# Vision tower kernel on one core: transfers cut into other sizes, stores moved to other steps, one step moved

### Which function is being tuned?

```python
# 32 images of 64 x 64 x 3; four layers of a Fourier operator with 32 channels
h = concat([grid, x]) @ P_w + P_b
for i in range(4):
    h_ft = rfft2(h)
    out_modes = einsum('bixy,ioxy->boxy', h_ft[:, :, :16, :16], w_c[i])
    spec = irfft2(out_modes, s=(64, 64))
    conv = conv2d_3x3(h, conv_w[i], 'SAME') + conv_b[i]
    h = leaky(spec + conv)
h = (leaky(h @ Q1_w + Q1_b) @ Q2_w + Q2_b)[..., 0]
h = h + attention(layernorm(h))          # small tail
h = h + mixture_ffn(layernorm(h))        # small tail
```

### What was edited?

Five things change. All halo loads are of 32 partitions (132 KB each, 16 a pair, where there were 8 of that size, one of 528 KB and two of 264 KB), copy 0 first, and copy 1 has a semaphore of its own that `convolve_columns` waits for. The store of a pair is cut into four pieces of 32 partitions; in the first layer they follow the two transposes of the pair just stored, later they follow steps of the next pair on TensorE (first row round, second row round, forward rows, two of its accumulators done). The weights come in 16 pieces of 256 KB, spread over pairs 2 to 13, where there were 4 of 1024 KB at pairs 2 to 5; the negation of a quarter of them waits for that quarter, and the mix of a later layer waits for all the negations. The masks of the tail come in 8 pieces of half the size. In `pair`, `rows_forward(T + 1)` stands behind both row rounds and no longer between them.

```diff
@@ -156,6 +156,7 @@
         s_x = sem("s_x")
         s_store = [sem("s_store0"), sem("s_store1")]
         s_halo = [sem("s_halo0"), sem("s_halo1")]
+        s_side = [sem("s_side0"), sem("s_side1")]
         s_xt = sem("s_xt")
         s_fx = sem("s_fx")
         s_ft = sem("s_ft")
@@ -313,6 +314,7 @@
 
         block = ctx.enter_context(nc.Block())
         NEGATED = 8
+        PIECES = 16
 
         def reached(eng, which, n):
 
@@ -360,7 +362,7 @@
 
         def halo_loads(T):
 
-            return 176 * ((T - PAIRS) // 2 + 1)
+            return 128 * ((T - PAIRS) // 2 + 1)
 
 
         @block.sync
@@ -374,7 +376,7 @@
                         sp.dma_start(dst, src).then_inc(s_const, 16)
 
             def load_weights(l, q):
-                n = GROUPS // 4
+                n = GROUPS // PIECES
                 sp.dma_start(wspec[:, n * q:n * q + n], spec_d[l, :, n * q:n * q + n]).then_inc(s_w, 16)
 
             def load_columns(p):
@@ -383,28 +385,27 @@
             def load_halo(T):
                 l, p = place(T)
                 k, src = T % 2, T - PAIRS
-                sp.wait_ge(s_store[src % 2], 16 * (src // 2 + 1))
+                sp.wait_ge(s_store[src % 2], 64 * (src // 2 + 1))
                 if src >= 2:
                     sp.wait_ge(s_acc, 4 * (T - 2) + 4)
+                n = 2 * UNIT
                 for h in range(2):
-                    to, of = TOP + 2 * UNIT * h, 2 * UNIT * h
-                    n = 2 * UNIT
+                    to, of = TOP + n * h, n * h
                     for f in range(4):
                         g = 32 * (2 * (f % 2) + (f // 2 ^ h))
                         sp.dma_start(halo[32 * f:32 * f + 32, k, 0, to:to + n],
                                      x_d[p, g:g + 32, of:of + n]).then_inc(s_halo[k], 16)
-                    if h == 0:
-                        sp.dma_start(halo[:, k, 1, to:to + n], x_d[p, :, of:of + n]).then_inc(s_halo[k], 16)
-                    for f in range(2):
-                        if h == 1:
-                            g = 64 * (1 - f)
-                            sp.dma_start(halo[64 * f:64 * f + 64, k, 1, to:to + n],
-                                         x_d[p, g:g + 64, of:of + n]).then_inc(s_halo[k], 16)
+                for h in range(2):
+                    to, of = TOP + n * h, n * h
+                    for f in range(4):
+                        g = 32 * (f ^ 2 * h)
+                        sp.dma_start(halo[32 * f:32 * f + 32, k, 1, to:to + n],
+                                     x_d[p, g:g + 32, of:of + n]).then_inc(s_side[k], 16)
 
             for k in range(2):
                 sp.dma_start(xcol[XCOL:96, k], fixed_d).then_inc(s_xcol[k], 16)
             load_columns(0)
-            for q in range(4):
+            for q in range(PIECES):
                 load_weights(0, q)
             load_columns(1)
             for dst, src in ((q1w[:], q1w_d), (q1b[:], q1b_d), (q2w[:], q2w_d), (q2b[:], q2b_d),
@@ -420,15 +421,16 @@
                     sp.wait_ge(s_mix, 4 * l + 4)
                 for p in range(2, PAIRS):
                     T = l * PAIRS + p
-                    if l < NL - 1 and p < 6:
-                        load_weights(l + 1, p - 2)
+                    for q in range(PIECES):
+                        if l < NL - 1 and p == 2 + 3 * q // 4:
+                            load_weights(l + 1, q)
                     if l == 0:
                         sp.wait_ge(s_acc, 4 * (T - 2) + 4)
                         load_columns(p)
                     else:
                         load_halo(T)
-                    if l == NL - 1 and 3 <= p < 7:
-                        b = slice(8 * (p - 3), 8 * (p - 3) + 8)
+                    if l == NL - 1 and 3 <= p < 11:
+                        b = slice(4 * (p - 3), 4 * (p - 3) + 4)
                         sp.wait_ge(s_mix, 4 * NL)
                         sp.dma_start(lq[64:128, b].rearrange("p b e s -> p (b e s)"), onehot_d[:, b]).then_inc(t_mask, 16)
                         sp.dma_start(kr[64:128, b].rearrange("p b n t -> p (b n t)"), causal_d[:, b]).then_inc(t_mask, 16)
@@ -453,9 +455,20 @@
             nc.gpsimd.memset(halo[:, :, :, TOP + PLANE:HALO], 0.0).then_inc(s_zero, 1)
 
             def store(X):
+                P = X + 1
                 pool.wait_ge(s_x, 4 * X + 4)
-                pool.dma_start(x_d[X % PAIRS], x_now[:, X % 2].rearrange("p i j -> p (i j)")
-                               ).then_inc(s_store[X % 2], 16)
+                for i in range(4):
+                    if P < PAIRS:
+                        pool.wait_ge(s_xt, 2 * P + 2 + min(i, 2))
+                    elif i == 2:
+                        pool.wait_ge(s_fx, P + 2)
+                    elif i == 3:
+                        pool.wait_ge(s_acc, 4 * P + 2)
+                    else:
+                        pool.wait_ge(s_seg, 2 * (P - PAIRS) + 1 + i)
+                    g = slice(32 * i, 32 * i + 32)
+                    pool.dma_start(x_d[X % PAIRS, g], x_now[g, X % 2].rearrange("p i j -> p (i j)")
+                                   ).then_inc(s_store[X % 2], 16)
 
             def store_h(p):
                 k = p % 2
@@ -487,7 +500,7 @@
             nc.gpsimd.memset(resid[:], 0.0).then_inc(t_zero2, 1)
             for k in range(2):
                 pool.wait_ge(s_hst[k], (PAIRS // 2) * 4 * 16)
-                pool.wait_ge(s_store[k], (NL - 1) * (PAIRS // 2) * 16)
+                pool.wait_ge(s_store[k], (NL - 1) * (PAIRS // 2) * 64)
 
 
         @block.tensor
@@ -554,7 +567,7 @@
                     pe.wait_ge(s_spec, l * PAIRS + 2)
                     pe.wait_ge(s_spec_dve, 2 * l)
                 for c in range(4):
-                    pe.wait_ge(s_neg, NEGATED * l + 2 * c + 2)
+                    pe.wait_ge(s_neg, 2 * c + 2 if l == 0 else NEGATED * (l + 1))
                     reached(pe, s_zt, 4 * l + c - 1 if c >= 2 else 0)
                     for fb in range(2):
                         for k1 in range(8):
@@ -625,6 +638,7 @@
 
                 l, p = place(T)
                 pe.wait_ge(s_seg, 2 * (T - PAIRS) + 2)
+                pe.wait_ge(s_side[T % 2], halo_loads(T))
                 for r in range(2):
                     for f in range(2):
                         for h in range(2):
@@ -770,8 +784,8 @@
                 for part in range(4):
                     spectral(T, part)
                 convolve_rows(T, 0)
+                convolve_rows(T, 1)
                 rows_forward(T + 1)
-                convolve_rows(T, 1)
                 convolve_columns(T, 0)
                 convolve_columns(T, 1)
                 if p < LAST:
@@ -855,7 +869,7 @@
             def scores(i):
 
                 if i == 0:
-                    pe.wait_ge(t_mask, 128)
+                    pe.wait_ge(t_mask, 256)
                 if i % 8 == 0:
                     pe.wait_ge(t_qd, 2 * (i // 8) + 2)
                     pe.wait_ge(t_kd, i // 8 + 1)
@@ -1037,7 +1051,7 @@
                 act.wait_ge(s_acc, evicted(T, u))
                 if u == 0:
                     if T < (NL - 1) * PAIRS + 2:
-                        reached(act, s_store[k], 16 * (T // 2))
+                        reached(act, s_store[k], 64 * (T // 2))
                         act.wait_ge(s_xt, 2 * T + 2)
                     else:
                         act.wait_ge(s_h1, 4 * (p - 1))
@@ -1233,10 +1247,12 @@
 
             def negate(l, *pieces):
 
-                dve.wait_ge(s_w, 64 * (l + 1))
                 for piece in pieces:
                     c, ql = piece // 2, piece % 2
-                    half = wspec[64 * ql + 32:64 * ql + 64].rearrange("p (k c n) a o -> p k c n a o", c=4, n=4)[:, :, c, :, 0, :]
+                    dve.wait_ge(s_w, 16 * PIECES * l + (16 * PIECES if l == 0 else 4 * PIECES * (c + 1)))
+                    half = wspec[64 * ql + 32:64 * ql + 64, 32 * c:32 * c + 32, 0, :]
+                    if l == 0:
+                        half = wspec[64 * ql + 32:64 * ql + 64].rearrange("p (k c n) a o -> p k c n a o", c=4, n=4)[:, :, c, :, 0, :]
                     vec.tensor_scalar(half, half, -1.0, None, ALU.mult).then_inc(s_neg, 1)
 
             def turn_modes(l, c):
```

### Where does the old version spend its time?

One profiled execution on the slowest core, in us unless ns is written; L12 is line 12 of the kernel. 1 busy time (PEld: TensorE's weight loads), 2 busy tenths in 40 slices (PEclk: granted clock), 3 DMA queues, 4 the chain that ended last, 5 costly groups with the idle time before them and its releaser, 6 DMA issues.

```text
span 1200.2 us, 47936 instructions
## 1 busy us (share of the span) xinstructions
PE 1079.8 (90%) x22416; PEld 554.9 (46%) x22416; DVE 609.3 (51%) x564; ACT 460.3 (38%) x889; POOL 84.0 (7%) x154
## 2 busy tenths in 40 slices
PE   4789998889999999998989998999899999899965
PEld 2445554634444443643545444544343443366722
DVE  5778897535455555553545556211132223277743
ACT  2246654122333333132323334133344345466423
POOL 2000000000000000000000000011212012110000
PEclk8999998999999999999999999999999999899986
DMA  9385558298776767586777777288454453000000
GB/s 315 127 267 171 151 165 254 73 256 251 220 218 198 222 211 216 154 269 189 229 210 218 218 221 218 76 205 209 104 149 120 109 149 80 5 6 1 2 1 18
DMA packets 51286, 194.26 MB, mean 162 GB/s; under 512 B 15024, under 2 KB 15792, under 8 KB 41136
## 3 DMA queue, kind: packets, MB, share of 16 engines
q1 hardware_dynamic: 41104, 138.23, 42.7%
q0 software_dynamic: 9984, 52.97, 12.2%
HBM read 138.19 MB, written 52.95 MB: 159 GB/s over the span
## 4 chain that ended last, share of the span: by engine, by line
PE 80%; issue 7%; DVE 7%; ACT 3%; DMA 1%; SPq 1%; DVEq 0%; ACTq 0%
PE psum L620 16%; PE psum L606 13%; PE psum L651 10%; PE psum L633 7%; PE psum L578 5%; PE psum L513 4%; PE psum L591 4%; PE psum L526 4%; PE psum L669 3%; PE psum L563 2%; PE psum L865 2%; PE psum L677 1%; DVE xt L1223 1%; DVE ft L1230 1%; DVE spec L1342 1%
## 5 line engine op out<-in xcount | busy, mean ns | idle before, releaser
L1044 ACT ACTIVATE x_now<-psum,conv_bias 128x512 f32<-128x512 f32 x256 | 155.5, 692 | 378.1 <-PE psum L633 295.8
L1253 DVE STREAM_TRANSPOSE vt<-psum 128x1024 f32<-128x1024 f32 x64 | 126.4, 1975 | 291.2 <-PE psum L578 291.2
L620 PE MATMUL psum<-halo,conv 64*32 64x512 f32 x3072 | 209.5, 606 | 21.6 <-issue 21.6
L1223 DVE STREAM_TRANSPOSE xt<-x_now 128x1024 f32<-128x1024 f32 x100 | 202.8, 2067 | 19.6 <-ACT x_now L1044 13.0
L606 PE MATMUL psum<-halo,conv 128*128 128x512 f32 x384 | 178.0, 605 | 2.6 <-DMA halo<-activations 1.9
L1230 DVE STREAM_TRANSPOSE ft<-psum 128x1024 f32<-128x1024 f32 x50 | 99.5, 1991 | 158.0 <-PE psum L513 158.0
L334 ACT ACTIVATE spec<-psum 32x128 f32<-32x128 f32 x372 | 143.8, 387 | 91.1 <-PE psum L526 87.3
L651 PEld LDWEIGHTS psum<-dft,vt 64*64 64x64 f32 x8192 | 126.1, 135 | 52.9 <-issue 52.7
L651 PE MATMUL psum<-dft,vt 64*64 64x64 f32 x8192 | 135.4, 220 | 5.1 <-issue 5.0
L620 PEld LDWEIGHTS psum<-halo,conv 64*32 64x32 f32 x3072 | 59.3, 108 | 130.3 <-issue 127.3
L606 PEld LDWEIGHTS psum<-halo,conv 128*128 128x128 f32 x384 | 68.5, 188 | 85.4 <-issue 76.8
(11 more groups left out here) (150 smaller groups left out, 786.7 us busy)
## 6 DMA issues: line engine op xcount, KB each, us to landing
activations<-x_now POOLq DMA_DIRECT2D x48, 1056.0 KB, 6.4
halo<-activations SPq DMA_DIRECT2D x384, 132.0 KB, 4.6
halo<-activations SPq DMA_DIRECT2D x48, 528.0 KB, 6.7
halo<-activations SPq DMA_DIRECT2D x96, 264.0 KB, 6.5
wspec<-in_spec SPq DMA_DIRECT2D x16, 1024.0 KB, 9.6
xcol<-in_xcol SPq DMA_DIRECT2D x16, 384.0 KB, 4.6
x_now<-in_ser SPq DMA_DIRECT2D x2, 1056.0 KB, 7.0
spec<-in_onehot SPq DMA_DIRECT2D x4, 512.0 KB, 9.0
```

The lines of the kernel that those rows point to most:

```text
L620: z = mm(acc[u][g:g + 32, :], weight[64 * f:64 * f + 64, s, :], window(T, 0, f, u, di, dj), start=False, stop=False, skip_group_check=True)
L1044: copy(x_now[:, k, 16 * u:16 * u + 16, 0:G], acc[u].rearrange("p (i j) -> p i j", j=G), ACT.Prelu, bias=conv_bias[:, l:l + 1], alpha=SLOPE ...
L1223: vec.transpose(xt[:, 32 * m:32 * m + 32, :], x_now[:, n % 2, :, 0:G].rearrange("p (i m) j -> p m j i", m=2)[:, m]).then_inc(s_xt, 1)
L1253: vec.transpose(vt[:, k].rearrange("p h r o -> p (h r) o").rearrange("p y o -> p o y"), backed.rearrange("p a b -> p (a b)").rearrange("p ...
```

### How long did it take before?

| | before |
|---|---|
| time, median of 2 runs | 1221.62 us (1218.56 to 1224.67) |
| profiled execution: its own time | 1201.96 us |
| its span | 1200.2 us |
| PE busy | 1079.8 us (90%) |
| DVE busy | 609.3 us (51%) |
| ACT busy | 460.3 us (38%) |
| mean granted TensorE clock | 0.968 of full speed |
| DMA, mean over the span | 162 GB/s; the queue of the loads 42.7% of the 16 engines' time, that of the stores 12.2% |
| instruction queue q8 | 176 packets, 2.88 MB |

### What did the forecast say?

The prediction took TensorE to bound the kernel where the change acts. From 1221.6 us it subtracted 26 us of gaps won back, nothing for the forward rows, giving 1195.6, said as 1196 us, range 1164 to 1226.

### What happened to the run time?

Faster: a run takes 5.5% less time than it did.

The changed kernel took 1141.17 us (median of 11 runs, 1139.29 to 1148.81), the kernel before, run beside it, 1212.71 us (median of 10, 1200.70 to 1224.94). The ratio is 0.9448, 95% interval 0.9412 to 0.9484: faster by 5.5%, about 70 us. The times of the kernel before spread over 24 us, those of the changed one over less than 10.

A forecast was written before the change was run, and what follows sets the result against it.

The forecast's parts named there:

- TensorE bounds the inner layers: In the inner layers a pair is a nearly closed chain of TensorE's matmuls, 14.29 us between centre convolutions.
- unexplained gaps: Stops of TensorE without a wait in the profile; 15 at the row rounds, 21.6 us together, costing about 52 us.
- late instruction blocks: Assumed at TensorE's gaps: its instructions are fetched through the same busy DMA engines and come late.
- which transfers do the harm: At the gap at 510.41: a burst of halo, 1056 KB store and 1024 KB weight piece within 7 us.
- buys nothing directly: In the inner layers, earlier halo arrival or a semaphore for its column copy gains nothing directly; the same matmuls remain.
- half of the 52 us back: At the row rounds, spread stores and weights break bursts and win 26 us; not all, since DMA stays busy.
- the pool of gaps: Row-round gaps of 21.6 us, scaled by 4.46 to 1.85 from one pair, cost about 52 us.
- The start of the sum: The time of the whole kernel before from which the gain was subtracted: 1221.6 us.
- moving the forward rows: Between the row rounds: worth nothing, as transpose waits are four, 10.2 us in one in the start; costs nothing either.
- The other side: Four stores and sixteen loads a pair add eight gaps of 4.46 us, 36 us: 1257 us; slower by over 2%: 0.08.

### Why was the prediction wrong?

The main cause of the outcome: three loads a pair of 528 and 264 KB were cut into pieces of 132 KB, and TensorE stands still less for late blocks of instructions (42.8 us of gaps before, 23.4 us with this part alone, 14.5 us in the changed kernel). With this part alone in the kernel before, the time fell from 1214.4 to 1170.4 us; with those three loads large again in the changed kernel, it rose from 1141.2 to 1181.6 us. The stores at steps of the next pair account for most of the rest (1158.4 us with the pieces issued at once), then the place of the forward rows (1153.0 us with them put back).

**Right: TensorE bounds the inner layers, and the gain lies in its unexplained gaps.** They fell from 42.8 to 14.5 us in sum, 28.3 us, and the slow matmuls around them went too. TensorE's busy time fell by 24.9 us, of which the new order explains 30 pairs x 0.28 = 8.4 us by estimate, so 16.5 us are left for matmuls that ran slower around late blocks. Gaps and slow matmuls together are 44.8 of the 60.9 us between the spans. The lower clock is about half of the 16.5 us: the mean granted clock was 0.968 over 1200.2 us before and 0.974 over 1139.3 us after, which is 38.4 and 29.6 us lost, 8.8 us less. The other 8 us or so, by difference, were lost at full clock. That late instruction blocks make the gaps was an assumption in the prediction. It is borne out: each of 150 gaps in eight traces ends 2.2 to 3.4 us after a packet of the instruction queue began.

**Wrong: which transfers do the harm.** This is the step that failed. The prediction blamed stores and weights that fall together with the loads, and put the change of the halo loads at nothing ("buys nothing directly"), as nothing waits for a halo. That is true, but the size of the halo loads decides how late the instructions come. The large halo loads were worth 40 us: with them put back in the changed kernel it took 1181.3 us. The rest of the change, in which the prediction had seen the gain, was worth 33 us then (1214.1 us for the kernel before), near the 26 us that it expected. Weights in 1024 KB pieces again took 1145.3 us, no measurable difference. The trace before had a hint: the gaps at 370.58, 510.41, 562.99 and 608.36 us all came within 5 us of the issue of the two 264 KB loads, and only the second had a weight piece near. It was no more than a hint, since a whole store had also been issued 6.8 to 8.5 us before each of them.

**Wrong: "I expect half of the 52 us back", because the DMA engines stay busy.** The engines did stay busy (44.8% and 16.4% of their time by the two queues, against 42.7% and 12.2% before), and 28.3 of the 42.8 us of gaps went all the same. The time was 1141 us where 1196 was said, so busy was the wrong measure. What the runs show to count is the size of single transfers. That it counts by what stands in an engine in front of an instruction packet is inferred. The queue of loads moves 138.25 MB in 0.448 x 16 x 1139.3 us, 16.9 KB in a microsecond of one engine, so the 33 KB that a 528 KB load gives each engine take about 2.0 us, by this estimate, and the 8 KB of a 132 KB load 0.5 us. The page "DMA: Bandwidth & Descriptors" of the Trainium skill, section "Queues, rings and completion order", says that an engine goes round its queues and drains a whole group of descriptors from one before it turns to the next. By that rule an instruction packet waits for one such group, and smaller transfers can shorten the wait; the runs agree in so far as data packets of the same number and bytes left 42.0 us of gaps when three loads a pair were large and 14.5 us when all were small. It is not the whole account, as four small pieces of a store issued at once brought gaps of up to 2.8 us back. No trace here shows when a block is asked for, so the waiting itself is not seen, only when the packet starts.

**Wrong in size: the pool of gaps.** Only the gaps at the row rounds were counted, 21.6 us of 42.8, and scaled by the cost of one pair, 4.46 us for a gap of 1.85 us. That ratio of 2.4 is too high, in part since it was read from a pair in which the clock fell, and it fell behind only six of the fifteen longest gaps. The 28.3 us of gaps that went took 44.8 us with them, a ratio of 1.6. So the pool was about 68 us instead of 52, and two thirds of the gaps went instead of half. The start of the sum was off as well: 1221.6 us was the median of two runs, 1212.7 us that of ten.

**Wrong: moving the forward rows "is worth nothing".** The prediction looked only at the waits for the transposes, and these did not move (14.9 us before, 13.3 us after). Another wait did: the column rounds wait until the last matmul of the row rounds has ended. TensorE's weight loads stood at that wait 32 times before and 3 times after. The column rounds ran in 1.72 instead of 1.96 us, and the pair in 14.01 instead of 14.29 us; with the old order put back the pair was at 14.29 us and the wait at 33 times again.

**The other side did not come.** More transfers in more steps could have put gaps into more pairs, to 1257 us; there were 23 gaps at TensorE's lines of the changed kernel against 28 before, and none longer than 1.2 us.

Still open: a store of 1056 KB in one piece but at a late step was not tried, so how the stores' part divides between size and time is not known. Nor was it tried whether the one load of 528 KB or the two of 264 KB do the harm, or what the smaller masks of the tail are worth. Some 8 us between the two spans are idle time not assigned to a cause.

### What carries over to other kernels?

When TensorE stops without a wait that the profile shows, look for a packet of the instruction queue beginning near the gap; if it is there, the cure is in the data transfers, even in those that nothing waits for. Cut the large loads that run under long stretches of matmuls into pieces first, since that is one small edit (here it gained 44 us), and only then spread the stores in time. Price a gap at more than its length: here the gaps and the slow matmuls around them came to 1.6 times the gaps. A wide spread of the times before may be a sign of such gaps: it shrank from 24 us to under 10. And when two steps on TensorE depend on each other, put an independent one between them: that took 0.28 us off each pair here.

### What did the runs show of the hardware?

- A late instruction block stops TensorE for up to 4.3 us, and TensorE goes on 2.2 to 3.4 us after the start of its 16 KB packet (150 gaps), which itself took 1.33 us in the case shown.
- With the halo loads of before in the changed kernel, the clock behind the gap of 4.34 us was granted at 0.51; behind a gap of 0.61 us in the changed kernel it stayed at full speed. Even so that gap cost more than its length: its pair took 15.39 us, 1.38 more than a pair without a gap (14.01 us), and TensorE was busy for 14.78 us of it. Part of a stop is thus counted as busy time. The stretches, first of the kernel with the halo loads put back, then of the changed kernel with the whole pair last (us, then busy PE, PEld, DVE, ACT, POOL, and granted clock, DMA share, GB/s):

```profile
872.50:876.90 4.40, 0.06 (x8) 0.01 (x2) 0.00 (x0) 0.41 (x1) 0.00 (x0) 1.00 0.47 95
876.90:880.00 3.10, 3.10 (x32) 0.92 (x40) 0.00 (x0) 0.00 (x0) 0.00 (x0) 0.51 0.02 5
```

```profile
525.79:526.40 0.61, 0.00 (x0) 0.00 (x0) 0.00 (x0) 0.00 (x0) 0.00 (x0) 1.00 0.85 249
526.40:529.60 3.20, 3.20 (x58) 1.50 (x65) 0.00 (x0) 0.00 (x0) 0.62 (x2) 1.00 0.96 248
518.26:533.65 15.39, 14.78 (x346) 8.20 (x345) 7.89 (x5) 5.50 (x12) 1.96 (x4) 1.00 0.88 250
```

- The clock did not fall behind every long gap: not behind one of 2.09 us, but to 0.68 in the stretch behind one of 1.85 us.
- The same 32 matmuls of the column rounds take 1.96 us when they wait for the end of the matmuls right before them, and 1.72 us when 16 independent matmuls stand between.
